# A fused two-block kernel: every engine's order laid out anew, in halves of 128 tokens

**Profile.** The page is one execution under the profiler, slowest core; times in us unless marked ns, Lnnn a source line. Parts: engine busy times, 40 slices in busy tenths (PEclk is TensorE's granted clock), DMA queues, the critical chain, the costliest instruction groups (busy, mean ns, idle before and its releaser), DMA issues.

```text
span 148.4 us, 3275 instructions; the slowest of 8 cores (147.5 to 148.4 us)
## 1 busy us (share of the span) xinstructions
PE 141.2 (95%) x1254; PEld 108.3 (73%) x1254; DVE 94.6 (64%) x243; ACT 87.1 (59%) x169; POOL 35.1 (24%) x42
## 2 busy tenths in 40 slices
PE   7969999989999999999999999999999999999992
PEld 2457455555899995999998999998466756538492
DVE  6588988785936611463387715915979989634661
ACT  3159978766566494465753443455548859874430
POOL 7495991033171000011650100000230000010100
PEclk9999999999999999999999999999999999999999
DMA  4999558930000000000000060000000000000002
GB/s 92 240 289 294 195 156 195 378 113 0 0 7 0 0 0 4 0 0 4 0 0 4 0 212 2 0 7 0 0 4 0 0 0 4 0 0 4 0 0 71
DMA packets 4350, 8.45 MB, mean 57 GB/s; under 512 B 368, under 2 KB 2672, under 8 KB 4336
## 3 DMA queue, kind: packets, MB, share of 16 engines
q1 hardware_dynamic: 4336, 8.25, 18.6%
HBM read 6.41 MB, written 0.26 MB: 45 GB/s over the span
## 4 chain that ended last, share of the span: by engine, by line
PE 80%; DVE 6%; issue 5%; DMA 3%; ACT 2%; SPq 1%; POOLq 1%; POOL 0%; DVEq 0%; ACTq 0%
PE pair L627 20%; PE pair L599 10%; PE pair L577 7%; PE pair L564 6%; PE pair L611 5%; PE pair L615 5%; PE pair L612 5%; DMA x<-in_x 3%; PE pair L687 3%; PE pair L680 3%; PE pair L587 3%; PE pair L660 2%; PE pair L649 2%; PE pair L714 2%; ACT probs L738 1%
## 5 line engine op out<-in xcount | busy, mean ns | idle before, releaser
L948 DVE TENSOR_REDUCE top<-pair 128x4 f32<-128x1024 f32 x32 | 38.3, 1221 | 5.5 <-PE pair L564 5.4
L738 ACT ACTIVATE hidden<-pair,second 128x256 f32<-128x256 f32 x64 | 27.3, 474 | 23.0 <-PE pair L615 22.4
L738 ACT ACTIVATE probs<-pair 128x1024 f32<-128x1024 f32 x32 | 31.7, 1024 | 6.7 <-PE pair L577 6.4
L627 PE MATMUL pair<-w,hidden 128*128 128x128 f32 x256 | 34.5, 277 | 0.0
L627 PEld LDWEIGHTS pair<-w,hidden 128*128 128x128 f32 x256 | 31.4, 191 | 0.7
L611 PE MATMUL pair<-xM_hi,w_hi 128*128 128x256 f32 x64 | 20.5, 321 | 0.0
L962 DVE SCALAR_TENSOR_TENSOR x<-pair,gates,x 128x128 f32<-128x128 f32 x32 | 9.7, 346 | 14.6 <-PE pair L627 14.2
L615 PE MATMUL pair<-xM_lo,w_hi 128*128 128x256 f32 x64 | 18.1, 283 | 0.0
L612 PE MATMUL pair<-xM_hi,w_lo 128*128 128x256 f32 x64 | 18.0, 281 | 0.0
L587 PE MATMUL pair<-warm 128*128 128x512 bf16 x50 | 16.5, 441 | 1.0 <-DVE warm L1119 1.0
L599 PE MATMUL pair<-probs,val 128*32 128x256 f32 x256 | 17.0, 385 | 0.3 <-ACT probs L738 0.2
(11 more groups left out here) (116 smaller groups left out, 178.7 us busy)
## 6 DMA issues: line engine op xcount, KB each, us to landing
w<-in_w SPq DMA_DIRECT2D x8, 512.0 KB, 8.3
pack<-qk_parts SPq DMA_DIRECT2D x6, 256.0 KB, 2.7
third<-in_third SPq DMA_DIRECT2D x1, 898.0 KB, 9.4
wgu<-in_wgu SPq DMA_DIRECT2D x1, 384.0 KB, 9.1
first<-in_first SPq DMA_DIRECT2D x1, 256.5 KB, 4.0
x<-in_x SPq DMA_DIRECT2D x2, 128.0 KB, 3.5
out<-x SPq DMA_DIRECT2D x2, 128.0 KB, 1.9
wd<-in_wd SPq DMA_DIRECT2D x1, 192.0 KB, 9.7
```

What stands on the lines that cost most here:

```text
L627: last = mm(banks[WORK_BANKS["result", b, e][0]][:, tile * P:(tile + 1) * P], hidden[:, (NCH * b + c) % RING, tile * P:(tile + 1) * P], w2 ...
L738: return nc.scalar.activation(dst, src, func, **kw)
L948: v.tensor_reduce(top[b][:, g, :, columns_of].rearrange("p c j -> p j c"), pair_banks("score", l, b, g, p), AX, ALU.max).then_inc(S["max_d ...
```

**Starting point.**

| | before |
|---|---|
| time, median of 3 runs | 150.56 us (150.04 to 153.04) |
| the profiled execution: time, span of its slowest core | 150.18 us, 148.4 us |
| TensorE matmul busy | 141.2 us (95%) |
| TensorE weight load busy (overlaps) | 108.3 us (73%) |
| VectorE busy | 94.6 us (64%) |
| ScalarE busy | 87.1 us (59%) |
| GpSimd busy | 35.1 us (24%) |
| mean granted TensorE clock, all cores | 0.997 to 1.000 |

**Computes.**

```
x: [16, 256, 128] f32
x = x + attention0(layernorm(x))     # 16 heads of width 8, softmax over 256 keys, output product
x = x + experts(layernorm(x))        # logits = x @ Wr + br ; gates = entmax 1.5 over 8 experts
                                     # sum over e of gates[:, e] * (relu(x @ W1[e] + b1[e]) @ W2[e] + b2[e])
x = x + attention1(layernorm(x))     # as above, with biases and rotary embedding on q and k
x = x + ffn(layernorm(x))            # (silu(x @ wg) * (x @ wu)) @ wd, weights int32 / 127, hidden 384
```

**Modification.** All slot tables are new, with new PSUM banks. Steps on 256 tokens become steps on 128: the transposes before each product (`P0x`, `Mx`, `P1x`, `Fx`), the heads' second transposes (`C`), the output products and residual sums (`J`), and each norm's statistics. The low part of the expert tokens is made by VectorE from PSUM and no longer by GpSimd, and VectorE takes over from ScalarE the plain copy of these tokens. The queue of loads waits for batch 0's tokens before it issues the expert weights, and one load of the second expert matrix changes places with a packing step. ScalarE gets one extra SiLU activation on a single column, ahead of the last heads copy and of the first SiLU of the last layer. The keep-busy matmuls go from 50 to 38. `Fd` of batch 0 moves ahead of batch 1's `Fx`, and its store ahead of batch 1's last layer.

```diff
+SINGLE_AT = {('P0xa', 0): 223, ('P0xb', 0): 238, ('P0k', 0): 253, ('P0q', 0): 277, ('P0v', 0): 295, ('k03', 0): 313, ('k00', 0): 333,
+    ('q00', 0): 346, ('k01', 0): 355, ('q03', 0): 369, ('q01', 0): 379, ('P0xb', 1): 388, ('q02', 0): 413, ('P0xa', 1): 423,
...
+    ('m10', 1): 4688, ('m11', 1): 4796, ('O1a', 0): 4805, ('O1b', 0): 4843, ('m12', 1): 4949, ('C1a', 0): 4958, ('C1b', 0): 4963,
+    ('m13', 1): 5047, ('J1b', 0): 5056, ('J1a', 0): 5110, ('Fxa', 0): 5245, ('Fxb', 0): 5252, ('O1a', 1): 5284, ('O1b', 1): 5304,
+    ('F1', 0): 5322, ('C1a', 1): 5341, ('F0', 0): 5346, ('C1b', 1): 5365, ('J1a', 1): 5382, ('F2', 0): 5392, ('J1b', 1): 5411,
+    ('Fd', 0): 5420, ('Fxa', 1): 5526, ('Fxb', 1): 5541, ('F0', 1): 5571, ('F1', 1): 5594, ('F2', 1): 5613, ('Fd', 1): 5644}
...
+SCALAR_AT = {('P0xa', 0): 235, ('P0xb', 0): 250, ('P0k', 0): 288, ('P0q', 0): 306, ('P0v', 0): 324, ('k03', 0): 343, ('q00', 0): 366,
+    ('k01', 0): 377, ('q03', 0): 393, ('P0xb', 1): 405, ('q01', 0): 412, ('w1_hi', 0): 424, ('P0xa', 1): 445, ('k02', 0): 453,
...
+    ('rope_q', 1): 4377, ('rope_k', 1): 4451, ('q13', 1): 4464, ('q11', 1): 4476, ('q10', 1): 4487, ('q12', 1): 4499,
+    ('k10', 1): 4511, ('k13', 1): 4526, ('k11', 1): 4579, ('k12', 1): 4594, ('C1a', 0): 4971, ('C1b', 0): 4979, ('silu', 0): 5207,
+    ('Fxb', 0): 5274, ('Fxa', 0): 5281, ('F1', 0): 5352, ('C1a', 1): 5363, ('F0', 0): 5375, ('C1b', 1): 5387, ('F2', 0): 5421,
+    ('Fxa', 1): 5538, ('Fxb', 1): 5553, ('F0', 1): 5604, ('F1', 1): 5623, ('F2', 1): 5642}
...
-WARM_AT = [38, 56, 73, 91, 108, 126, 144, 161, 179, 196, 214, 249, 609, 618, 627, 637, 683, 715, 752, 762, 888, 897, 906, 1249, 1278,
-    1488, 1497, 4146, 4156, 4165, 4234, 5128, 5138, 5231, 5290, 5299, 5367, 5376, 5483, 5492, 5502, 5511, 5520, 5529, 5538, 5548,
-    5557, 5566, 5600, 5609]
...
+SYNC_AT = {('pack1', 0): 3269, ('store', 0): 5549, ('store', 1): 5729}
...
+WARM_AT = [38, 56, 73, 91, 108, 126, 144, 161, 179, 196, 571, 580, 589, 746, 755, 910, 938, 947, 956, 1073, 1381, 1483, 1493, 4092,
+    4102, 4111, 4120, 4232, 4697, 4706, 5067, 5165, 5175, 5184, 5257, 5266, 5545, 5554]
...
-OPERAND = {"P0q": "P0x", "P0k": "P0x", "P0v": "P0x", "P1q": "P1x", "P1k": "P1x", "P1v": "P1x", "J0": "C0", "J1": "C1", "R": "Mx", "B2": "GT"}
+OPERANDS = {**{f"P{l}{part}": (f"P{l}xa", f"P{l}xb") for l in range(2) for part in "qkv"}, "R": ("Mxa", "Mxb"), "B2": ("GT",),
+            **{f"J{l}{half}": (f"C{l}{half}",) for l in range(2) for half in "ab"}}
...
             load_tokens(1)
+            sp.wait_ge(S["x0_loaded"][0], 16)
             load_weight(w1, "w1")
             if (0, 0) not in PACKED_BY_PE:
                 pack_parts(0, 0)
             load(second[:, :], t["second"], S["second_loaded"])
-            load_weight(w2, "w2", range(LOADS // 2))
+            load_weight(w2, "w2", range(1))
             if (0, 1) not in PACKED_BY_PE:
                 pack_parts(0, 1)
-            load_weight(w2, "w2", range(LOADS // 2, LOADS))
+            load_weight(w2, "w2", range(1, LOADS))
...
+                by_half = name in ("P0q", "P0k", "P0v", "P1v")
+                for operand in halves[0:1] if by_half else halves:
+                    pe.wait_ge(freed(operand, b), freed_count(operand, b))
                 o, kind = banks[bank_of(name, b)], name[0]
-                if name in ("P1x", "P0x", "Mx", "Fx"):
-                    n = {"P1x": "1", "P0x": "0", "Mx": "M", "Fx": "F"}[name]
-                    if name == "P0x":
+                if name[:2] in ("P1", "P0", "Mx", "Fx") and name[-1] in "ab":
+                    n, c = {"P1": "1", "P0": "0", "Mx": "M", "Fx": "F"}[name[:2]], "ab".index(name[-1])
+                    if name == "P0xa":
                         pe.wait_ge(S["first_loaded"], 16)
+                    pe.wait_ge(S["xn_made"][n], TC * b + c + 1)
+                    last = tr(o[:, 0:P], xn[b][:, c * P:(c + 1) * P], ident)
+                elif name in ("P0q", "P0k"):
                     for c in range(TC):
-                        pe.wait_ge(S["xn_made"][n], TC * b + c + 1)
-                        last = tr(o[:, c * P:(c + 1) * P], xn[b][:, c * P:(c + 1) * P], ident)
-                elif name in ("P0q", "P0k"):
-                    last = mm(o[:, 0:T], wqk0[:, int(name == "P0k"), :], xT[b][:, :], start=True, stop=True)
+                        if c == 1:
+                            pe.wait_ge(freed("P0xb", b), freed_count("P0xb", b))
+                        last = mm(o[:, c * P:(c + 1) * P], wqk0[:, int(name == "P0k"), :], xT[b][:, c * P:(c + 1) * P], start=True, stop=True)
...
                 elif kind == "C":
-                    for c in range(TC):
-                        half = f"O{name[1]}{'ab'[c]}"
-                        pe.wait_ge(freed(half, b), freed_count(half, b))
-                        last = tr(o[:, c * P:(c + 1) * P], heads[b][:, c, :], ident)
+                    half = f"O{name[1:]}"
+                    pe.wait_ge(freed(half, b), freed_count(half, b))
+                    last = tr(o[:, 0:P], heads[b][:, "ab".index(name[2]), :], ident)
                 elif kind == "J":
-                    l = int(name[1])
+                    l, c = int(name[1]), "ab".index(name[2])
                     if l == 0 and b == 0:
                         pe.wait_ge(S["second_loaded"], 16)
-                    for c in range(TC):
-                        last = mm(o[:, c * P:(c + 1) * P], headsn_T[b][:, c * P:(c + 1) * P], wo[l], start=True, stop=True)
...
-                if name == "Fx":
-                    ready()
-                    f(xF_hi[b][:, :], o[:, 0:T]).then_inc(S["xF_hi_made"][b], 1)
-                elif name in ("P1x", "P0x"):
-                    ready()
-                    f(xT[b][:, :], o[:, 0:T]).then_inc(freed(name, b), 1)
-                elif name == "Mx":
-                    ready()
-                    f(xT[b][:, :], o[:, 0:T])
-                    f(xM_hi[b][:, :], o[:, 0:T]).then_inc(freed(name, b), 1)
+                c = "ab".index(name[-1]) if name[-1] in "ab" else None
+                if name[:2] in ("Mx", "Fx"):
+                    ready()
+                    made = S["xM_hi_made" if name[0] == "M" else "xF_hi_made"][b]
+                    f(xM_hi[b][:, c * P:(c + 1) * P], o[:, 0:P]).then_inc(made, 1)
+                elif name[:3] in ("P1x", "P0x"):
+                    ready()
+                    f(xT[b][:, c * P:(c + 1) * P], o[:, 0:P]).then_inc(freed(name, b), 1)
...
+                    elif name == "silu":
+                        f(silu_tried[:, :], key_col, ACT.Silu)
...
-            def tokens_low(b):
-                pool.wait_ge(freed("Mx", b), freed_count("Mx", b))
-                g.tensor_tensor(xM_lo[b][:, :], xT[b][:, :], xM_hi[b][:, :].bitcast(F32), ALU.subtract).then_inc(S["xM_lo_made"][b], 1)
...
-            def norm_stats(n, b):
+            def norm_stats(n, b, c):
                 x = {"0": x0, "M": x1, "1": x2, "F": x3}[n][b]
                 if n == "0":
                     dve.wait_ge(S["x0_loaded"][b], 16)
                 elif n == "1":
-                    dve.wait_ge(S["gated"][b], E)
+                    dve.wait_ge(S["gated"][b], E if c == 1 else E - 1)
+                    if c == 0:
+                        dve.wait_ge(S["first_half_gated"][b], 1)
                 else:
-                    made = {"M": "J0", "F": "J1"}[n]
+                    made = {"M": "J0", "F": "J1"}[n] + "ab"[c]
                     dve.wait_ge(freed(made, b), freed_count(made, b))
-                for c in range(TC):
-                    v.bn_stats(stats[n][b][:, c, :], x[:, c * P:(c + 1) * P]).then_inc(S["ln_step"][n], 1)
+                v.bn_stats(stats[n][b][:, c, :], x[:, c * P:(c + 1) * P]).then_inc(S["ln_step"][n], 1)
+                if c == 0:
+                    return
...
-                elif name == "J0":
-                    ready()
-                    v.tensor_tensor(x1[b][:, :], x0[b][:, :], o[:, 0:TC * P], ALU.add).then_inc(freed(name, b), 1)
-                elif name == "J1":
+                elif name[:2] == "J0":
+                    ready()
+                    v.tensor_tensor(x1[b][:, half], x0[b][:, half], o[:, 0:P], ALU.add).then_inc(freed(name, b), 1)
+                elif name[:2] == "J1":
                     dve.wait_ge(S["x2_biased"][b], 1)
                     ready()
-                    v.tensor_tensor(x3[b][:, :], x2[b][:, :], o[:, 0:TC * P], ALU.add).then_inc(freed(name, b), 1)
+                    v.tensor_tensor(x3[b][:, half], x2[b][:, half], o[:, 0:P], ALU.add).then_inc(freed(name, b), 1)
+                elif name[:2] == "Mx":
+                    if step == 0:
+                        dve.wait_ge(S["xM_hi_made"][b], 1 + "ab".index(name[2]))
+                        v.tensor_tensor(xM_lo[b][:, half], o[:, 0:P], xM_hi[b][:, half].bitcast(F32), ALU.subtract).then_inc(S["xM_lo_made"][b], 1)
+                    else:
+                        dve.wait_ge(S["xM_hi_made"][b], 1 + "ab".index(name[2]))
```

(154 more changed lines are left out.)

**Outcome.** The edit cost 1.8% of the run time.

The changed kernel takes 153.13 us (median of 4 runs, 152.99 to 153.69) against 150.88 us for the kernel before measured beside it. The ratio is 1.0175, with a 95% interval of 1.0118 to 1.0233: slower by 1.2 to 2.3%. The forecast was 147.8 us.

A forecast was written before the change was run, and what follows sets the result against it. TensorE sets the pace from about 39 to 102 us; gains lie in its waits at start and end. 0.9 + 1.3 + 0.7, less a small part of 0.4, is about 2.8: 147.8 us from 150.56, range 146.2 to 149.4.

The forecast's parts named there:

- The start: Kernel start: holding expert loads until batch 0's tokens land, plus half-sized transposes and copies, starts the chain earlier, gaining 0.9 us.
- The end: Tail: batch 0's down projections move ahead of batch 1's last norm, batch 1's follow its activations; gain 1.3 us.
- Halves in the last layers: Last layers: halving the sum, the transposes and the copies overlaps some 0.7 us more.
- The table load: Tail: the SiLU table load (1.28 us) goes ahead of the last heads copy; up to 0.4 us can be lost.
- The rival: Tail: twelve fewer keep-busy matmuls lower TensorE's clock, costing 5 us, giving 152.8 us; chance 0.06 of slower by over 2%.

**Why the prediction was wrong.**

The change was forecast to save 2.8 us (147.8 us) and cost 2.25 us: 153.13 us against 150.88, ratio 1.0175 (1.0118 to 1.0233). Two steps failed. The start, said to gain 0.9 us, came 0.7 us later; and the sum had no term for a loss of TensorE's clock there.

**The main cause is TensorE's rate in the first 28 us.** The change drops two keep-busy matmuls before batch 0's projections. It also leaves TensorE idle for up to 2.5 us before its first packing product (the matmuls that bring batch 0's queries and keys into place by the placement matrices), because VectorE first waits for batch 1's tokens and then makes all six casts of these matrices. In each of the four runs one or two of the eight cores had a fallen clock; in the profiled execution the granted clock was 0.50, the lower of its two levels, from 11.6 to 18.4 us on one core and from 23.9 to 27.3 us on another. From the first packing product to the end these two took 141.8 and 140.6 us, the cores with a whole clock 138.6 to 139.5, and the slowest core sets the time. With six keep-busy matmuls put into that gap and nothing else changed, the kernel took 151.39 us (ratio 1.0063) and every core's mean clock was 0.997 or more. With the two start matmuls put back as well it took 150.46 us, ratio 1.0005 (0.9972 to 1.0037). The two alone left a fallen clock in five of ten runs, and taking the two out of the kernel before cost it 0.4%. The Trainium skill, "TensorE: Matmul & The Clock Gate", section "What's actually happening", says that "the default state is throttled, and activity releases the throttle". The trace agrees: of the start matmuls of 512 columns the first follow each other at 0.43 us, and the six in the gap, once the rate is up, take 1.47 us together. Why one core falls and another does not stays open.

**The start, said to gain 0.9 us: this step failed.** It held that keeping back the expert loads brings batch 1's tokens forward. Their statistics started at 6.22 us on average before and 6.37 after. With the hold alone taken out it was 6.01, and with the hold in place and only TensorE or VectorE slots changed, 5.9 to 6.3 in four kernels: the hold moved nothing that can be seen. The step also passed over the order on VectorE. The casts that batch 0 needs all went behind the wait for batch 1, and took 2.0 to 2.3 us on six cores (before, five casts took 1.9 us on two cores and 1.0 on the others). So the first packing product starts at 8.5 to 10.3 us, 9.52 on average, against 8.5 to 9.5, 8.85 on average. That order alone is no remedy: with batch 0's steps ahead of the wait the product started at 7.7 to 8.4 us, but TensorE then stood 1.3 us before batch 1's transposes, six cores lost the clock, and the kernel took 153.72 us.

**The end, said to gain 1.3 us by the down products (the last matmuls of each batch): right.** From batch 1's last transposes to the end of the span core 5, which kept its clock, took 8.3 us before and 7.1 after, 1.2 us less.

**Halves in the last layers, said to gain 0.7 us: mis-sized.** From the last heads copy (ScalarE's copy of the attention heads) to those transposes it was 7.00 us before and 6.62 after on this core: 0.4 us, with batch 0's down products in that stretch.

**The table load, said to cost up to 0.4 us: right in kind, mis-sized in the sum.** The last heads copy waited for it. In the kernel with batch 0's casts ahead of batch 1's statistics, taking the extra activation out made the tail 0.43 us shorter, in one execution of each; the sum had charged about 0.1.

**What the sum left out lies in the second attention.** On the same core, from batch 1's transposes for it to the last heads copy, it was 133.10 - 107.44 = 25.7 us before and 133.47 - 106.39 = 27.1 after. These are rows of core 5, before and, in the second fence, after:

```profile
107.44 0.44 PE L642 MATMUL pair<-first,xn 128*128 128x128 f32 x2
...
140.10 0.49 PE L642 MATMUL pair<-first,xn 128*128 128x128 f32 x2 [0.17 <-DVE xn L940]
```

```profile
106.39 0.33 PE L653 MATMUL pair<-first,xn 128*128 128x128 f32 x1
...
128.00 3.78 ACT L753 ACTIVATE probs<-pair 128x1024 f32<-128x1024 f32 x4
```

Some 0.5 us of the 1.4 is the table load. The rest goes with the new order, in which four exponentials stand in a row on ScalarE at the end (128.00 to 131.78 us) where there were two. Which step of that order costs it was not tried. A part may only have changed sides: batch 0's transposes for the last layer now stand ahead of the last heads copy (132.83 us), before they stood behind it (134.53). From batch 1's transposes for the second attention to its last ones it is 1.0 us longer, where a gain was forecast. So from the first packing product to the end a core that keeps its clock gains 138.87 - 138.63 = 0.24 us, and not the 1.9 that the forecast had behind the start. This is why the kernel with its clock given back (150.46 us) is no faster than the kernel before.

**The rival was half right.** The forecast named a fall of the clock as the way to be slower, at 152.8 us and with a chance of 6%. It put the fall in the tail, because the dropped keep-busy matmuls were counted as a total (50 to 38). They matter by place: in the tail the clock stayed at 1.00, with batch 0's down products in the place of ten of them; at the start nothing took the place of two, and a new idle stretch came with it. That 152.8 us is near the measured 153.13 is luck: it was the forecast gain less 5 us lost in the tail, and what was measured is some 3 us lost at the start with next to no gain.

**What to carry to other kernels.**

When a change drops keep-busy matmuls or reorders the engine that feeds TensorE, look at each stretch in which TensorE will be idle, on all cores and not on one: the time is that of the unluckiest core. An in-order engine that is told to wait for the second batch's data holds up the first batch behind it, however short the work is. And test a suspected clock loss by filling the gap with work that nobody needs: here six such matmuls took nothing off any chain and gave back 1.1 of the 1.75%.

**What the runs showed of the hardware.**

- An idle stretch of about 2.5 us on TensorE (core 4 of the changed kernel, 7.6 to 10.1 us) was followed, from 11.6 us on, by 6.8 us at the lower clock. Cores 2 and 3, idle from about 7.8 and 8.1 to 9.56 and 9.87 us, kept theirs. On core 0 the fall at 23.9 us came behind a wait of 0.4 us; core 1 waited 0.9 us at the same place and kept its clock. With batch 0's casts put ahead of batch 1's statistics, TensorE idled 1.3 us on all eight cores; six lost their clock behind it, two kept theirs. The length of one gap alone does not tell the fall.
- The granted clock reads 1.00 in stretches in which the matmuls run at half rate: on core 0 of the changed kernel the eight projection matmuls at 6.66 us took 2.07 us in place of 1.16. The first change of the clock in the trace of this core is its rise, at 10.25 us (4.8 to 6.9 us on the six other cores that have one), and the view counts 1.00 ahead of the first change. At the start, durations have to be read, not the clock.
- VectorE's six casts and GpSimd's power and clearing operations hold each other up, in one of two ways. With GpSimd idle the six took 1.20 us (on all cores, with batch 0's casts ahead of batch 1's statistics). In the changed kernel they took 2.0 us or more on six cores: the first four 0.26 to 0.31 us each, but the last two, of 1.06 to 1.43 us, ended only behind GpSimd's clearing of the tile `top`, which took 0.95 us, and the power operation ahead of it 0.74. On cores 5 and 6 they took 1.24 us, and the power operation 1.11 and the clearing 1.33. The Trainium skill, "SBUF — State Buffer", section "Who interferes with whom", names the port pair that these two engines share as the one place where engines contend for SBUF, by an exclusive lock. The trace agrees: on core 1 the clearing ends at 9.24 us and the last two casts at 9.4 and 9.5. These are its rows:

```profile
8.25 1.24 DVE L927 CAST places<-first 128x128 fp32r<-128x128 f32 x2
...
8.29 0.95 POOL L888 MEMSET top<- 128x1024 f32 x1
```
